# Chunk two's FFN as one chain of four tiles in place of two chains of two, with new orders for all engines

**Profile.** How to read it: one execution, slowest core, us unless ns; L and a number is a source line. 1 busy time by engine, 2 the same in 40 slices (tenths; PEclk the granted TensorE clock), 3 DMA queues, 4 the chain that set the end, 5 groups by cost and what they waited for, 6 DMA issues and landing times.

```text
span 258.4 us, 8019 instructions
## 1 busy us (share of the span) xinstructions
PE 221.2 (86%) x3229; PEld 144.4 (56%) x3229; DVE 172.1 (67%) x536; ACT 192.1 (74%) x277; POOL 79.7 (31%) x132
## 2 busy tenths in 40 slices
PE   7984899899878888978797899989999998669980
PEld 5973465555544434765364455655566565648870
DVE  1685782497997500499949756896754679957745
ACT  4225798998979999789799889799888874444441
POOL 4011532983425101346215532351222500410200
PEclk9999579999999999999999999999999999957998
DMA  6616024210003330000133010010000010010011
GB/s 165 159 36 170 1 43 106 61 23 3 0 3 72 94 84 0 6 3 3 41 84 84 0 42 0 6 42 4 0 3 20 5 44 3 18 43 1 0 46 41
DMA packets 12357, 10.04 MB, mean 39 GB/s; under 512 B 3648, under 2 KB 9280, under 8 KB 12320
## 3 DMA queue, kind: packets, MB, share of 16 engines
q1 hardware_dynamic: 11728, 9.18, 14.8%
q10 hardware_dynamic: 592, 0.34, 0.5%
HBM read 2.09 MB, written 1.05 MB: 12 GB/s over the span
## 4 chain that ended last, share of the span: by engine, by line
PE 52%; DVE 19%; ACT 11%; issue 8%; POOL 5%; DMA 2%; SPq 1%; DVEq 0%; ACTq 0%; POOLq 0%
PE ps L1067 16%; ACT probs L662 9%; PE ps L1033 6%; PE ps L1163 5%; PE ps L1074 5%; PE ps L1155 4%; PE ps L1022 4%; PE ps L1131 3%; PE ps L1146 3%; PE ps L1061 3%; POOL probs L534 2%; DMA q_stack<-turned_q 2%; DVE rot L826 1%; DVE rot_b L821 1%; DVE spread L835 1%
## 5 line engine op out<-in xcount | busy, mean ns | idle before, releaser
L662 ACT ACTIVATE probs<-ps 128x1024 f32<-128x1024 f32 x160 | 152.6, 1031 | 22.6 <-PE ps L1033 15.3
L534 POOL TENSOR_SCALAR_AFFINE_SELECT probs<-probs 128x512 f32<-128x512 f32 (+1 forms) x48 | 39.2, 825 | 83.9 <-ACT probs L662 83.8
L1067 PE MATMUL ps<-probs,v_even 128*32 128x256 f32 (+1 forms) x640 | 48.7, 376 | 9.9 <-ACT probs L662 5.9
L1067 PE MATMUL ps<-probs,v_odd 128*32 128x256 f32 (+1 forms) x640 | 47.4, 366 | 0.0
L1033 PE MATMUL ps<-q_stack,k_stack_g 32*128 32x256 f32 (+1 forms) x640 | 39.2, 329 | 6.4 <-ACT probs L662 3.2
L1033 PEld LDWEIGHTS ps<-q_stack,k_stack_g 32*128 32x128 f32 x640 | 24.6, 191 | 31.2 <-ACT probs L662 23.6
L1067 PEld LDWEIGHTS ps<-probs,v_odd 128*32 128x32 f32 x640 | 21.6, 112 | 11.0 <-issue 0.9
L1067 PEld LDWEIGHTS ps<-probs,v_even 128*32 128x32 f32 x640 | 14.1, 110 | 23.9 <-ACT probs L662 11.9
L811 DVE COPY v_raw<-ps 128x64 f32<-128x64 f32 x16 | 3.5, 218 | 29.6 <-PE ps L1131 29.5
L1163 PE MATMUL ps<-w2q,h_t 128*128 128x128 f32 x128 | 16.2, 280 | 1.6 <-ACT h_t L618 1.6
L1163 PEld LDWEIGHTS ps<-w2q,h_t 128*128 128x128 f32 x128 | 14.9, 191 | 4.1 <-issue 2.1
(11 more groups left out here) (129 smaller groups left out, 349.4 us busy)
## 6 DMA issues: line engine op xcount, KB each, us to landing
q_stack<-turned_q SPq DMA_DIRECT2D x30, 128.0 KB, 2.4
x<-in_L_attn_hidden SPq DMA_DIRECT2D x4, 256.0 KB, 3.7
k_stack_g<-turned_k SPq DMA_DIRECT2D x8, 128.0 KB, 2.4
v_shift<-v_turn SPq DMA_DIRECT2D x3, 192.0 KB, 2.6
out<-x SPq DMA_DIRECT2D x2, 256.0 KB, 3.2
out<-x SPq DMA_DIRECT2D x4, 128.0 KB, 1.8
w1n<-in_L_ffn_W SPq DMA_DIRECT2D x1, 256.0 KB, 3.3
w2n<-in_L_ffn_W SPq DMA_DIRECT2D x1, 256.0 KB, 3.1
```

The costliest lines, as they stand in the source:

```text
L534: nc.gpsimd.affine_select(out=blk, in_=blk, compare_op=ALU.is_ge, fill=0.0, base=0, pattern=[[0, 2 * len(cols)], [1, P]], channel_multipli ...
L662: nc.scalar.activation(probs[step % RING][:, :, :], ps[:, bank:bank + 2, :], ACT.Exp, scale=SCALE)\
L1067: ins = nc.tensor.matmul(ps[rows, unit.bank, to:to + width], (v_even, v_odd)[h][b][:, kt, g, :], p[:, g % 2, at:at + width], start=first a ...
```

**Old kernel.**

| what | us |
|---|---|
| time, median of 3 runs (lowest, highest) | 259.34 (257.34, 259.84) |
| the profiled execution's own time | 260.27 |
| its span | 258.4 |
| TensorE matmuls busy | 221.2 (86%) |
| ScalarE busy | 192.1 (74%) |
| VectorE busy | 172.1 (67%) |
| GpSimd busy | 79.7 (31%) |
| mean granted TensorE clock | 0.957 of full |

**Reference program.**

```python
def rmsnorm(x, w):
    return x * jax.lax.rsqrt(jnp.mean(x * x, axis=-1, keepdims=True) + EPS) * w

def global_latent_attn(x, wq, w_kv_down, w_k_up, w_v_up, wo):     # causal
    q = split_heads(x @ wq, H)
    latent = x @ w_kv_down
    k = split_heads(latent @ w_k_up, KVH)
    v = split_heads(latent @ w_v_up, KVH)
    q, k = (rope(q, BASE_G), rope(k, BASE_G))
    q, k = (qk_norm(q), qk_norm(k))
    k, v = (repeat_kv(k), repeat_kv(v))
    ...
    return merge_heads(sdpa(q, k, v, causal)) @ wo
...
x = hidden
x = x + global_latent_attn(rmsnorm(x, norm1_w), g_wq, g_kv_down, g_k_up, g_v_up, g_wo)
x = x + local_gqa_attn(rmsnorm(x, norm2_w), l_wq, l_wk, l_wv, l_wo)   # window of 32 keys
...
h = jax.nn.relu(jnp.einsum('bsd,fd->bsf', x, Wq1) + b1)    # Wq: weights rounded to -1, 0, 1
out = jnp.einsum('bsf,df->bsd', h, Wq2) + b2
...
x = _layernorm(x + attention(x))
x = _layernorm(x + ffn(x))
```

**Change tried.** Only the lists of tokens differ. F2a and F2b become one chain F2 of four tiles: its matmuls H are 512 columns wide instead of twice 256, and its layer norms, evictions and store handle four tiles at once. The order of F3's halves is turned round (a before b). The lists of all engines are arranged anew: Q1.G1, K.G2, T1 and others move in the first two thirds, some evictions change between VectorE and ScalarE (Q0E.G1 and L3a's queries go to ScalarE, KE.G2 and KE.G3 to VectorE), and the last third is this. The order of the attention's fills and units is the same.

```diff
 ORDER = {
     "pe": """
...
-        s a P0.L3a s a s Y0.F0 a Y1.F0 s a Y2.F0 s Y3.F0 a s a K.L3a s Q0.L3a a s X.F1 a s a H0.F1 s a s W.L3b a X.L3b W.F2a
-        H1.F1 P0.L3b a W.F2b H2.F1 H3.F1 Y0.F1 Y1.F1 Y2.F1 Y3.F1 K.L3b Q0.L3b s a X.F2a X.F2b W.F3a H0.F2a H0.F2b H1.F2a W.F3b
-        H1.F2b H2.F2a H2.F2b H3.F2a H3.F2b X.F3a Y0.F2a Y0.F2b Y1.F2a X.F3b Y1.F2b H0.F3b H0.F3a H1.F3b H1.F3a H2.F3b H2.F3a
-        H3.F3b H3.F3a Y0.F3b Y0.F3a Y1.F3b Y1.F3a
+        a P0.L3a s a s Y0.F0 a s Y1.F0 a s a Y2.F0 s a Y3.F0 s s K.L3a a s a a Q0.L3a X.F1 W.L3b a X.L3b s P0.L3b H0.F1 W.F2 a
+        H1.F1 H2.F1 H3.F1 K.L3b Y0.F1 Y1.F1 Q0.L3b W.F3a Y2.F1 Y3.F1 s X.F2 a H0.F2 H1.F2 H2.F2 H3.F2 W.F3b Y0.F2 Y1.F2 X.F3a
+        Y2.F2 Y3.F2 H0.F3a X.F3b H1.F3a H0.F3b H2.F3a H1.F3b H3.F3a H2.F3b Y0.F3a H3.F3b Y1.F3a Y0.F3b Y1.F3b
...
     "act": """
...
-        XE.F1 e e H0E.F1 e e e e XE.L3b H1E.F1 SQ0.L3b H2E.F1 H3E.F1 GN.L3b G1.F2b KE.L3b QX.L3b QY.L3b G2.F1 G1.F2a e e
-        XE.F2a XE.F2b H0E.F2a H0E.F2b H1E.F2a G1.F3a H2E.F2a H2E.F2b H3E.F2a H3E.F2b XE.F3a G1.F3b XE.F3b G2.F2a H0E.F3b
-        H0E.F3a G2.F2b H1E.F3b H1E.F3a H2E.F3b H2E.F3a H3E.F3b H3E.F3a G2.F3b G2.F3a
+        e e e QX.L3a XE.F1 QY.L3a XE.L3b e e H0E.F1 SQ0.L3b GN.L3b H1E.F1 H2E.F1 H3E.F1 KE.L3b G1.F2 QX.L3b QY.L3b e e G2.F1
+        XE.F2 H0E.F2 H1E.F2 H2E.F2 G1.F3a XE.F3a G1.F3b H0E.F3a XE.F3b H1E.F3a H0E.F3b H2E.F3a G2.F2 H3E.F3a H2E.F3b H3E.F3b
+        G2.F3a G2.F3b
...
     "dve": """
...
-        QY.L3a B2.F0 u T.L3b u T.F2a WE.L3b M.L3b u WE.F2a T.F2b R0.L3b u WE.F2b N1.L3b A1.F2b N2.L3b B1.F2b N3.L3b A2.F1
-        A1.F2a B2.F1 B1.F2a T.F3a u WE.F3a T.F3b A1.F3a WE.F3b H1E.F2b B1.F3a A1.F3b B1.F3b A2.F2a A2.F2b B2.F2a B2.F2b A2.F3b
-        A2.F3a B2.F3b B2.F3a
+        T.L3b u WE.L3b M.L3b u T.F2 R0.L3b WE.F2 N1.L3b u N2.L3b A1.F2 N3.L3b T.F3a B1.F2 A2.F1 B2.F1 u WE.F3a T.F3b A1.F3a
+        H3E.F2 WE.F3b B1.F3a A1.F3b B1.F3b A2.F2 H1E.F3b B2.F2 A2.F3a A2.F3b B2.F3a B2.F3b
...
     "sp": """
...
-        SH.L3b ST.F1 ST.F2a ST.F2b ST.F3b ST.F3a
+        SH.L3b ST.F1 ST.F2 ST.F3a ST.F3b
```

More of the change, by code:

```diff
@@ L37 @@
     "pe": """
[L38 to L41, removed]
@@ L42 @@
-        a P0.L2 s a s Q0.L1 a s a s P1.L2 a s H1.F0 a s a H2.F0 s K.L2 a s a s W.L3a a s Q0.L2 a s a s W.F1 a s H3.F0 a X.L3a
-        s a P0.L3a s a s Y0.F0 a Y1.F0 s a Y2.F0 s Y3.F0 a s a K.L3a s Q0.L3a a s X.F1 a s a H0.F1 s a s W.L3b a X.L3b W.F2a
-        H1.F1 P0.L3b a W.F2b H2.F1 H3.F1 Y0.F1 Y1.F1 Y2.F1 Y3.F1 K.L3b Q0.L3b s a X.F2a X.F2b W.F3a H0.F2a H0.F2b H1.F2a W.F3b
-        H1.F2b H2.F2a H2.F2b H3.F2a H3.F2b X.F3a Y0.F2a Y0.F2b Y1.F2a X.F3b Y1.F2b H0.F3b H0.F3a H1.F3b H1.F3a H2.F3b H2.F3a
@@ L46 @@
-        H3.F3b H3.F3a Y0.F3b Y0.F3a Y1.F3b Y1.F3a
+        I.8 WD X.G0 WU I.2 P0.G0 P1.G0 X.G1 D.23 K.G0 Q0.G0 Q1.G0 P0.G1 P1.G1 D.4 s s a s a s K.G1 s a Q0.G1 s a Q1.G1 s a a s
+        a s a s X.G2 a s P0.G2 a s P1.G2 a s a GM s a s a s W.L0 a X.L0 s a P0.L0 s a P1.L0 s a s a s K.G2 a s Q0.G2 a s Q1.G2
+        a s T1 a s a T2 s a K.L0 s a Q0.L0 s a s a s a s a s a s a s a s a s X.G3 a s P0.G3 a s P1.G3 a s s a W.L1 s a a X.L1
+        s P0.L1 s a s K.G3 a s a a Q0.G3 s a W.F0 s a Q1.G3 s P1.L1 a s a X.F0 s a H0.F0 s a W.L2 s a s K.L1 a s Q0.L1 s a a s
@@ L47 @@
+        X.L2 a s a P0.L2 s a s P1.L2 a s H1.F0 a s a H2.F0 s K.L2 a s a s W.L3a a W.F1 s a Q0.L2 s a s a s a s H3.F0 a X.L3a s
+        a P0.L3a s a s Y0.F0 a s Y1.F0 a s a Y2.F0 s a Y3.F0 s s K.L3a a s a a Q0.L3a X.F1 W.L3b a X.L3b s P0.L3b H0.F1 W.F2 a
+        H1.F1 H2.F1 H3.F1 K.L3b Y0.F1 Y1.F1 Q0.L3b W.F3a Y2.F1 Y3.F1 s X.F2 a H0.F2 H1.F2 H2.F2 H3.F2 W.F3b Y0.F2 Y1.F2 X.F3a
+        Y2.F2 Y3.F2 H0.F3a X.F3b H1.F3a H0.F3b H2.F3a H1.F3b H3.F3a H2.F3b Y0.F3a H3.F3b Y1.F3a Y0.F3b Y1.F3b
         """,
@@ L48 @@
     "act": """
[L49 to L52, removed]
@@ L53 @@
-        e GN.L2 e e H2E.F0 e e KE.L2 e e e e e e e e e e e e G1.F1 XE.L3a e e e e SQ0.L3a e e GN.L3a e e e e e e e e e e G2.F0
-        XE.F1 e e H0E.F1 e e e e XE.L3b H1E.F1 SQ0.L3b H2E.F1 H3E.F1 GN.L3b G1.F2b KE.L3b QX.L3b QY.L3b G2.F1 G1.F2a e e
-        XE.F2a XE.F2b H0E.F2a H0E.F2b H1E.F2a G1.F3a H2E.F2a H2E.F2b H3E.F2a H3E.F2b XE.F3a G1.F3b XE.F3b G2.F2a H0E.F3b
-        H0E.F3a G2.F2b H1E.F3b H1E.F3a H2E.F3b H2E.F3a H3E.F3b H3E.F3a G2.F3b G2.F3a
+        XE.G0 M.G0 XE.G1 SQ0.G0 SQ1.G0 GN.G0 KE.G0 Q0E.G0 QA.G0 WS SQ0.G1 e e SQ1.G1 e e GN.G1 e e e e e e Q0E.G1 e e e e e e
@@ new lines @@
+        e e e e XE.G2 e e e e SQ0.G2 e e e e e e e e SQ1.G2 XE.L0 e e GN.G2 e e e e e e e e SQ0.L0 e e SQ1.L0 e e e e GN.L0 e
+        e e e e e e e e e e e e e e e e e e e e e e e XE.G3 e e SQ0.G3 e e e e e e SQ1.G3 e e GN.G3 XE.L1 e e e e e e e e
+        SQ0.L1 Q0E.G3 e e e e G1.F0 e e e e SQ1.L1 XE.F0 e e GN.L1 e e e e e e e e e e e e XE.L2 e e e e e e SQ0.L2 SQ1.L2 e e
+        GN.L2 e e H2E.F0 e e KE.L2 e e e e e e G1.F1 e e e e e e e e XE.L3a e e e e e e e e SQ0.L3a e e GN.L3a e e e e G2.F0 e
@@ L57 @@
+        e e e QX.L3a XE.F1 QY.L3a XE.L3b e e H0E.F1 SQ0.L3b GN.L3b H1E.F1 H2E.F1 H3E.F1 KE.L3b G1.F2 QX.L3b QY.L3b e e G2.F1
+        XE.F2 H0E.F2 H1E.F2 H2E.F2 G1.F3a XE.F3a G1.F3b H0E.F3a XE.F3b H1E.F3a H0E.F3b H2E.F3a G2.F2 H3E.F3a H2E.F3b H3E.F3b
+        G2.F3a G2.F3b
         """,
     "dve": """
-        WDE WQ.0 WUE R0.G0 R1.G0 N1.G0 N2.G0 N3.G0 N4.G0 M.G1 Q1E.G0 R0.G1 R1.G1 WQ.1 HR N1.G1 N2.G1 N3.G1 KE.G1 N4.G1 u
-        Q0E.G1 M.G2 Q1E.G1 R0.G2 u R1.G2 T.L0 TW WE.L0 M.L0 N1.G2 R0.L0 N2.G2 R1.L0 N3.G2 N4.G2 T1E M.G3 T2E u N1.L0 N2.L0
@@ L61 @@
-        Q0E.G2 N3.L0 KE.L0 QX.L0 QY.L0 Q1E.G2 R0.G3 u R1.G3 u T.L1 u WE.L1 N1.G3 M.L1 N2.G3 R0.L1 u N3.G3 T.F0 N4.G3 WE.F0
-        A1.F0 Q1E.G3 R1.L1 B1.F0 u N1.L1 T.L2 N2.L1 H0E.F0 N3.L1 KE.L1 WE.L2 M.L2 R0.L2 QX.L1 QY.L1 R1.L2 N1.L2 H1E.F0 u N2.L2
-        u N3.L2 u T.L3a T.F1 WE.L3a M.L3a QX.L2 QY.L2 WE.F1 A1.F1 H3E.F0 B1.F1 R0.L3a N1.L3a N2.L3a N3.L3a A2.F0 KE.L3a QX.L3a
-        QY.L3a B2.F0 u T.L3b u T.F2a WE.L3b M.L3b u WE.F2a T.F2b R0.L3b u WE.F2b N1.L3b A1.F2b N2.L3b B1.F2b N3.L3b A2.F1
@@ L65 @@
-        A1.F2a B2.F1 B1.F2a T.F3a u WE.F3a T.F3b A1.F3a WE.F3b H1E.F2b B1.F3a A1.F3b B1.F3b A2.F2a A2.F2b B2.F2a B2.F2b A2.F3b
-        A2.F3a B2.F3b B2.F3a
+        WDE WQ.0 WUE R0.G0 R1.G0 N1.G0 N2.G0 N3.G0 N4.G0 M.G1 Q1E.G0 R0.G1 R1.G1 WQ.1 HR N1.G1 N2.G1 N3.G1 KE.G1 N4.G1 u M.G2
+        Q1E.G1 R0.G2 u R1.G2 T.L0 TW WE.L0 M.L0 N1.G2 R0.L0 N2.G2 R1.L0 N3.G2 N4.G2 KE.G2 M.G3 Q0E.G2 u Q1E.G2 N1.L0 T1E N2.L0
+        T2E N3.L0 KE.L0 QX.L0 QY.L0 R0.G3 u R1.G3 u T.L1 u WE.L1 N1.G3 M.L1 N2.G3 R0.L1 u N3.G3 KE.G3 N4.G3 T.F0 WE.F0 A1.F0
@@ L67 @@
+        Q1E.G3 B1.F0 R1.L1 u N1.L1 T.L2 H0E.F0 N2.L1 WE.L2 N3.L1 M.L2 KE.L1 QX.L1 QY.L1 R0.L2 R1.L2 N1.L2 H1E.F0 u N2.L2 u
+        N3.L2 u T.L3a T.F1 WE.L3a M.L3a WE.F1 A1.F1 QX.L2 B1.F1 QY.L2 H3E.F0 R0.L3a N1.L3a N2.L3a A2.F0 N3.L3a B2.F0 KE.L3a u
+        T.L3b u WE.L3b M.L3b u T.F2 R0.L3b WE.F2 N1.L3b u N2.L3b A1.F2 N3.L3b T.F3a B1.F2 A2.F1 B2.F1 u WE.F3a T.F3b A1.F3a
+        H3E.F2 WE.F3b B1.F3a A1.F3b B1.F3b A2.F2 H1E.F3b B2.F2 A2.F3a A2.F3b B2.F3a B2.F3b
         """,
@@ L69 @@
         VS.G0 m m m m m m VS.G1 m m m m m m LC m m XA.L0 VS.G2 m m m m VS.L0 m m m m m m m m m m XA.L1 m m VS.G3 m m m m m m
-        XB.F0 VS.L1 m m XA.L2 m m m m VS.L2 XA.L3a m m XB.F1 VS.L3a m m m m XA.L3b VS.L3b XB.F2b XB.F2a XB.F3a XB.F3b
+        XB.F0 VS.L1 XA.L2 m m m m m m VS.L2 XA.L3a XB.F1 m m m VS.L3a m m m XA.L3b VS.L3b XB.F2 XB.F3a XB.F3b
         """,
     "sp": """
-        KD.G0 QD0.G0 QD1.G0 KD.G1 QD0.G1 QD1.G1 MD KD.G2 QD0.G2 SH.L0 QD1.G2 KD.G3 QD0.G3 QD1.G3 SH.L1 SH.L2 SH.L3a ST.F0
-        SH.L3b ST.F1 ST.F2a ST.F2b ST.F3b ST.F3a
+        KD.G0 QD0.G0 QD1.G0 KD.G1 QD0.G1 QD1.G1 MD KD.G2 QD0.G2 QD1.G2 SH.L0 KD.G3 QD0.G3 QD1.G3 SH.L1 SH.L2 SH.L3a ST.F0
+        SH.L3b ST.F1 ST.F2 ST.F3a ST.F3b
         """,
```

**Forecast.** The end is set in the last 40 us by a latency chain through VectorE and ScalarE, whose waits TensorE fills with FFN work; 259.3 - 2.5 - 1.5 - 0.7 + 1 = 255.6 us, range 251.5 to 260.5.

**Outcome.** The kernel now needs 1.4% less time.

The kernel after took 258.95 us in the median of 20 runs (254.55 to 260.18), the kernel before 259.45 (257.34 to 262.4, also 20). The ratio is 0.9857, with a 95% interval from 0.9816 to 0.9898: faster by 1.4%, or 3.7 us of 259.45. Over all runs the gain is smaller: the medians are 0.5 us apart and the means 1.5 us (259.64 and 258.13), because the other 14 runs of the kernel after take 258.45 us and more, most of them at a lower mean clock (0.982 at 254.55 us, 0.952 at 260.18).

A forecast was written before the change was run, and what follows sets the result against it.

The forecast's parts named there:

- Gaps closed: Last 40 us: filler moved before the last scores and last values removes about 2.5 of TensorE's 4.1 us idle time.
- The clock: Last 40 us: with less idle time the clock dips less; some 4 us shorter at full clock, 1.5 counted.
- The end: Behind the last matmul: both last additions queue on VectorE; finishing F3a first was worth about 0.7 us.
- New waits of the undivided chain: First output tile waits for VectorE's eviction of H3, and X.F3b may come late; 1 us charged against the gain.
- L3b not slowed: Second half of chunk three's local attention is not slowed, as VectorE handles fewer small operations; no size given.
- No gain in the first 190 us: Up to about 200 us: the orders only shuffle the same work, shared by TensorE and ScalarE; no gain counted.

**Why the prediction was right, and which of its steps were not.**

The forecast was 255.6 us and faster; the ratio of 0.9857 puts the kernel at 255.7 (0.9857 x 259.45). The direction held. That the sum held is partly luck: much less idle time went than forecast and the clock gave much more, and the two errors largely cancel. Over all runs the gain is also smaller than the 3.7 us of the forecast, 0.5 us between the medians and 1.5 between the means.

**The main cause.** In the last 70 us (the tail: from a point near 189 us where TensorE has done the same work under both lists, to the end) TensorE had two gaps of 2 us close together, ahead of the last scores and of the last values of the attention, and its clock fell to one half from the end of the first gap on, for some 10 us (226.4 to 236.8). The change lays FFN work into the first gap, and in its profile the tail runs at full clock. With the kernel before left as it was, but with useless transposes in the two gaps, the time fell by 1.6% (interval 0.9 to 2.3%), as much as by the whole change (1.4%). In the profiles that is 3.3 of the 4.5 us that the tail gained. With the new order kept and only the filler put back to its old place, the gain was gone: 1.0023 of before, against 0.9857 (there the local attention's last scores also came 2.1 us later, so this overstates the filler). The clocks on record point the same way: where the mean clock of a run was 0.964 or 0.965, the spans were 256.6 to 257.6 us in twelve runs of the kernel before and 256.3 to 257.4 in six of the kernel after, 0.3 us apart in the mean. The full clock is not assured by the change: in two other profiles with the second gap as in the kernel after (one with the lists before in front, one with chunk two in halves) it fell again behind that gap, for some 3.4 us, and their tails gained 2.7 and 2.4 us.

**Gaps closed: 2.5 us expected, less 1 us for new ones.** In the last 40 us TensorE's waits fell from 5.7 to 3.6 us, so 2.1 against the net 1.5. Over the whole tail they fell only from 6.1 to 5.9, and this step failed: the new order has three waits of 1.11, 0.89 and 0.33 us between 204 and 215 us, for exponentials and for a query eviction, where the kernel before had one of 0.43. The forecast had reckoned with new waits only at the undivided chain's output tiles and at the second transposes of F3, at 1 us. The first gap was closed as forecast. The second was not, and this step failed too: the transposes of chunk two were to lie between the last scores and the last values, 1.12 us of filler. They lie there in the list, but they start 1.96 us late, released by the last exponentials. The code says why: behind the last scores the next free PSUM bank is one that scores have used, and whoever takes such a bank waits for all exponentials. So they waited for the same thing as the values that they were to bridge. Whether another bank would let them start was not tried.

**The clock: 1.5 us expected, 3.3 measured.** This term was too small by half. The estimate took some 4 us as the ceiling and counted less than half of it. TensorE's busy time in the tail fell from 56.81 to 53.07 us, 3.7 of the 4.5 us that the tail gained; in the kernel before with its gaps kept busy it is 53.3 without the useless transposes, so 3.5 us are to be had with the same real work. Records tell it directly: in the tail of before the four transposes of chunk two take 1.12 us, and 0.66 with the gaps kept busy.

**The end: 0.7 us expected, some 0.4 measured.** The two last additions were to stop queueing on VectorE, and they did. These are TensorE's last records, of before and of after:

```profile
248.20 3.81 PE L1163 MATMUL ps<-w2q,h_t 128*128 128x128 f32 x32 [0.74 <-ACT h_t L618]
```

```profile
247.23 2.84 PE L1161 MATMUL ps<-w2q,h_t 128*128 128x128 f32 x24
```

Before, the last addition (252.56) began 0.55 us behind the end of the last matmul (248.20 + 3.81), after (250.18) 0.11 us (247.23 + 2.84). The ends of matmuls are modelled in the profile, so the 0.44 us are an estimate. From that addition on nothing changed: 5.84 us to the end of the span before (258.4 - 252.56) and 5.82 after (256.0 - 250.18). The forecast had both additions of before behind the last matmul; the first, at 251.22, starts ahead of its end.

**New waits of the undivided chain: 1 us expected.** There were 0.49 us ahead of the output tiles, for VectorE's eviction of H3, which is what the forecast named, and 0.74 ahead of L3b's keys, which it had not charged; with chunk two in halves again the latter is still 0.47, so little of it belongs to the undivided chain. The chain itself did little: with the new order kept and chunk two cut in halves again, the tail of the profile was 0.3 us longer than that of a profile with the undivided chain and the same slow spell. The measured ratios, 0.9933 and 0.9857 with overlapping intervals, would allow 2 us for it, but the medians over all runs, 257.24 and 258.95, point the other way, so its worth is not settled.

**L3b not slowed.** From the start of its projection to the last scores it took 11.7 us before (214.68 to 226.37) and 11.85 after (216.17 to 228.02). The chain of latency kept its length; more work fits beside it. The reason given, fewer small operations on VectorE, counts for little: with chunk two in halves it took 12.0 us.

**No gain in the first 190 us.** The profile of after was 2.1 us later there, which looked like a cost of the new lists. With the old lists in front and the new ones behind, the kernel came out at 0.9878 of before, no better than the whole change, so a cost of 2 us is not seen. In five profiles with the new lists in front that point of equal work comes at 187.38, 187.49, 189.84, 190.43 and 190.89 us, in three with the old ones at 186.67, 188.75 and 188.76. The late ones have more slow spells, as the clock of the 40 slices shows, first after (190.89), then the new order with chunk two in halves (187.38):

```profile
PEclk9999599999979999999799999999999999999999
```

```profile
PEclk9998699999999999999999999999999999999997
```

Whether the new lists invite those spells, seen near 75 or 126 us only with them and in three of their five profiles, or whether this is chance in eight profiles, stays open.

**What to carry to other kernels.**

Where a latency chain leaves TensorE without work, spread the filler over the gaps of the chain instead of spending it ahead of the first one; and before prizing an order for the work that it moves, fill the gaps with work of no use and see how much of the gain is only the clock. Check what a filler itself waits for: here the bank that it took hung on the very exponentials that it was to bridge. Count idle time over a whole stretch of equal work: here a gap of 2 us was closed in the last 40 us while waits of 1.9 us more opened ahead of them. Where executions differ by where the clock falls, compare stretches of equal work and their granted clock, not one span with another.

**What was not expected of the hardware.**

Twenty-two transposes of the identity, 1.47 and 1.31 us long in the records, made the kernel 1.6% faster. Before, the clock of TensorE was full up to the first of two gaps of 2.1 and 2.0 us; behind it the clock fell, and five microseconds about the end of the second show 0.50, the level of 1.2 GHz, in this stretch of the kernel before:

```profile
230.00:235.00 5.00, 4.04 (x41) 3.48 (x42) 1.67 (x5) 1.68 (x3) 0.25 (x1) 0.50 0.06 16
```

The Trainium skill, "TensorE: Matmul & The Clock Gate", section "What's actually happening", says that a gate lets through part or all of TensorE's clock pulses, depending on how busy it has lately been. The trace agrees: the same lists with the gaps kept busy show 1.00 there.

One gap of 1.96 us was not alike in its effect. In the profile of after the clock stayed full behind it, with the old lists in front or with chunk two in halves it fell, and the transposes behind it took 0.66 us in the first and 1.11 and 1.10 in the others. Between the two profiles with the same lists there the tail differs by 1.8 us (66.93 and 65.11), of which TensorE's busy time, 54.48 and 53.07 us, makes 1.4.
